# Turning the next pair's tiles ahead of the last two long bursts of an iteration of attention

## The edit

The two turns (fills 0 and 1) leave step 0 and take place in steps 24 and 28 of the iteration before, after the ring's items of that step and ahead of its long burst. The first iteration still makes its own turns. The remaining fills are set at even distances: fill 2 moves up to steps 1 to 3, fills 7 and 8 are issued in two steps instead of three and taken out one step earlier. Some steps of GpSimd's row work move (`NORM_GAIN_STEP`, `OUT_NORM_STEP`, `RESIDUAL_STEP`). In the eight-step units of the iterations with tiles, the turn of the maxima stands second in step k = 4 instead of third.

```diff
-PROJECTED = {(0, "start"): [(0, 0, 0, 6)], (0, "end"): [(1, 0, 0, 6)],
-             (2, "end"): [(2, 0, 0, 6)], (3, "mid"): [(2, 1, 0, 3)], (3, "end"): [(2, 1, 3, 6)]}
-for _fill in range(3, 9):
+PROJECTED = {}
+for _fill in range(2, 7):
     PROJECTED[4 * _fill - 7, "end"] = [(_fill, 0, 0, 4)]
     PROJECTED[4 * _fill - 6, "mid"] = [(_fill, 0, 4, 6)]
     PROJECTED[4 * _fill - 6, "end"] = [(_fill, 1, 0, 2)]
     PROJECTED[4 * _fill - 5, "mid"] = [(_fill, 1, 2, 4)]
     PROJECTED[4 * _fill - 5, "end"] = [(_fill, 1, 4, 6)]
+for _fill in (7, 8):
+    PROJECTED[4 * _fill - 7, "end"] = [(_fill, 0, 0, 4)]
+    PROJECTED[4 * _fill - 6, "mid"] = [(_fill, 0, 4, 6), (_fill, 1, 0, 2)]
+    PROJECTED[4 * _fill - 6, "end"] = [(_fill, 1, 2, 6)]
...
-EVACUATED = {0: 0, 1: 1, 2: 4, 3: 8, 4: 12, 5: 16, 6: 20, 7: 24, 8: 28, 9: 31}
+EVACUATED = {2: 4, 3: 8, 4: 12, 5: 16, 6: 20, 7: 23, 8: 27, 9: 31}
+NEXT_TURNED = {24: 0, 28: 1}
...
-RESIDUAL_STEP = {12: 0, 24: 1}
+RESIDUAL_STEP = {12: 0, 27: 1}
 NORM_SCALE_STEP = {15: 0, 20: 1}
-NORM_GAIN_STEP = {16: 0, 28: 1}
-OUT_NORM_STEP = {19: 0, 24: 1}
+NORM_GAIN_STEP = {16: 0, 24: 1}
+OUT_NORM_STEP = {19: 0, 20: 1}
...
             items = {4: [(8, 2, 0), (9, 2, 1), (10, 1, 16)], 5: [(11, 2, 2), (12, 2, 3)],
                      6: [(13, 2, 4), (14, 2, 5)], 7: [(15, 2, 6), (16, 2, 7)]}
+            if long:
+                items[4] = [(8, 2, 0), (9, 1, 16), (10, 2, 1)]
...
                                     if (fill, part, lo) == (8, 0, 0):
 
-                                        pe.wait_ge(tile_ev, 8 * (i + LEAD + 1 if tiles else PAIRS) + PAIR_BEFORE)
+                                        pe.wait_ge(tile_ev, (8 * (i + LEAD + 1) + (1 if more else 0) if tiles else 8 * PAIRS) + PAIR_BEFORE)
+                                    elif (fill, part, lo) == (9, 0, 0) and more:
+
+                                        pe.wait_ge(tile_ev, 8 * (i + LEAD + 1) + 2 + PAIR_BEFORE)
                                     out_part(pair, fill - 8, part, lo=lo, hi=hi)
 
+                        if first and step == 0:
+                            stage(LEAD, 0, 0)
...
+                        if more and step in NEXT_TURNED:
+                            a = NEXT_TURNED[step]
+                            if a == 1 and outs:
+
+                                pe.wait_ge(out_summed, 2 * pair + 1 + ONE)
+                            stage(i + LEAD + 1, a, 0)
...
-            iteration(0, True, False, first=True)
+            iteration(0, True, False, first=True, more=True)
             with pe.Fori(1, FIRST_OUTS) as i:
-                iteration(i, True, False)
+                iteration(i, True, False, more=True)
             with pe.Fori(FIRST_OUTS, LAST_TILES - 1) as i:
-                iteration(i, True, True)
+                iteration(i, True, True, more=True)
             iteration(LAST_TILES - 1, True, True)
...
-                    if fill in (0, 1):
-                        tile_high(i + LEAD, fill)
+                    if first and step < 2:
+                        tile_high(LEAD, step)
                     paired = tiles or (turning and s == 0)
                     exps(i, step, paired)
+                    if more and step - 1 in NEXT_TURNED:
+                        tile_high(i + LEAD + 1, NEXT_TURNED[step - 1])
...
                         ring(uses[:1])
-                        if tiles and fill in (0, 1):
-                            take(i + LEAD, fill)
+                        if first and step < 2:
+                            take(LEAD, step)
                         ring(uses[1:])
+                        if norms and step in NEXT_TURNED:
+                            take(i + LEAD + 1, NEXT_TURNED[step])
```

More of the change, by code:

```diff
@@ L75 @@
 OUT_HIGH_SHORT = {19: 0, 21: 1}
-V_STORE_STEP = {22: 0, 26: 1}
+V_STORE_STEP = {22: 0, 25: 1}
 RECIP_STEP = 9
@@ L329, in conditioned_attention, with ring_items @@
             11: (18, 20), 12: (20, 21), 13: (21, 23), 14: (23, 25)}
-        def ring_items(k):
+        def ring_items(k, long):
             if k < 4:
@@ L336, in ring_items, with ring_uses @@
                      6: [(13, 2, 4), (14, 2, 5)], 7: [(15, 2, 6), (16, 2, 7)]}
+            if long:
+                items[4] = [(8, 2, 0), (9, 1, 16), (10, 2, 1)]
             return items[k]
-        def ring_uses(i, s, k, last):
+        def ring_uses(i, s, k, last, long):
             uses = []
-            for pos, ahead, item in ring_items(k):
+            for pos, ahead, item in ring_items(k, long):
                 if last and s + ahead > 3:
@@ L375, in conditioned_attention @@
         FIN_BANK = [ps_st[:, 0, :], ps_st[:, 1, :], ps_st[:, 2, :], ps_a[:, 0, :], ps_a[:, 1, :], ps_w[:], ps_s[:], ps_o[:]]
-        RING_ALL = max(use[3] for s in range(4) for k in range(8) for use in ring_uses(LAST, s, k, True)) + 1
+        RING_ALL = max(use[3] for s in range(4) for k in range(8) for use in ring_uses(LAST, s, k, True, False)) + 1
         block = ctx.enter_context(nc.Block())
@@ L864, in _, with iteration @@
                 turned_scores(0, 0, 0, e)
-            def iteration(i, tiles, outs, first=False, last=False, turning=False):
+            def iteration(i, tiles, outs, first=False, last=False, turning=False, more=False):
                 pair = i - FIRST_OUTS
@@ L870, in iteration @@
                         step = 8 * s + k
-                        uses = ring_uses(i, s, k, last)
+                        uses = ring_uses(i, s, k, last, tiles)
                         def project(at):
@@ L883, in project @@
                                 if fill < 8 and tiles:
-                                    if fill == 0 and outs:
+                                    if (fill, part, lo) == (2, 0, 0) and outs:
                                         pe.wait_ge(out_summed, 2 * pair + ONE)
@@ L937, in iteration @@
                                 slab_sums(*(before if k == 1 else (i, s)), (k - 3) // 2 % 4)
+                        if first and step == 0:
+                            stage(LEAD, 1, 0)
                         project("end")
```

## The program it belongs to

```python
def _sln(h, w, ln_g, ln_b, Wg, bg, Wb, bb):
    mu = jnp.mean(h, axis=-1, keepdims=True)
    var = jnp.mean((h - mu) ** 2, axis=-1, keepdims=True)
    ln = (h - mu) / jnp.sqrt(var + EPS) * ln_g + ln_b
    gamma = (w @ Wg.T + bg)[:, None, :]
    beta = (w @ Wb.T + bb)[:, None, :]
    return gamma * ln + beta
...
h = _sln(hidden, w, ln_g, ln_b, Wg, bg, Wb, bb)
qkv = (h @ Wqkv.T + bqkv).reshape(B, N, num_heads, hd, 3)
q, k, v = ...
energy = jnp.einsum('bhqd,bhkd->bhqk', q, k)
att = jax.nn.softmax(energy, axis=-1) / D ** 0.5
out = jnp.einsum('bhqk,bhkd->bhqd', att, v)
out = jnp.moveaxis(out, 1, 2).reshape(B, N, D)
out = out @ Wp.T + bp
h1 = out + hidden
h2 = _sln(h1, w, ln_g, ln_b, Wg, bg, Wb, bb)
return h2 + h1
```

## Baseline

| | |
|---|---|
| time, median of 3 runs | 1467.14 us (1466.74 to 1469.93) |
| profiled execution | 1469.71 us, its span 1468.0 us |
| granted TensorE clock, mean | 0.982 |
| TensorE busy (matmuls) | 1379.9 us, 94% |
| VectorE busy | 923.3 us, 63% |
| ScalarE busy | 709.1 us, 48% |
| GpSimd busy | 835.6 us, 57% |
| half_max (L1273), VectorE | 1024 times, 688 ns each |

### Profiler output for the unedited kernel

How to read it: one execution, slowest core, us unless ns; L and a number is a source line. 1 busy time by engine, 2 the same in 40 slices (tenths; PEclk the granted TensorE clock), 3 DMA queues, 4 the chain that set the end, 5 groups by cost and what they waited for, 6 DMA issues and landing times.

```text
span 1468.0 us, 35895 instructions
## 1 busy us (share of the span) xinstructions
PE 1379.9 (94%) x11460; PEld 937.7 (64%) x11460; DVE 923.3 (63%) x1634; ACT 709.1 (48%) x1374; POOL 835.6 (57%) x691
## 2 busy tenths in 40 slices
PE   6898999999999999999999999999899999999994
PEld 4887766767675767667676767676455554545562
DVE  5345766676666767666666667666556666666635
ACT  4221455555555545455454555555454545454441
POOL 2443265656565778878687888876724141313635
PEclk9999899999999999999999999999899999999997
DMA  6567534333334544445454544435342423233221
GB/s 232 158 186 219 124 99 116 96 101 94 108 106 111 155 114 132 98 138 143 129 145 108 151 109 135 108 114 127 109 131 81 110 66 103 84 101 108 70 66 61
DMA packets 216705, 174.13 MB, mean 119 GB/s; under 512 B 105492, under 2 KB 186516, under 8 KB 216632
## 3 DMA queue, kind: packets, MB, share of 16 engines
q1 hardware_dynamic: 214456, 166.83, 42.2%
q0 software_dynamic: 1984, 6.29, 1.1%
q10 hardware_dynamic: 192, 0.07, 0.0%
HBM read 113.29 MB, written 58.51 MB: 117 GB/s over the span
## 4 chain that ended last, share of the span: by engine, by line
PE 75%; DVE 8%; issue 8%; POOL 4%; DMA 2%; SPq 1%; ACT 1%; POOLq 1%; DVEq 0%; ACTq 0%
PE ps_a L767 15%; PE ps_o L798 14%; PE ps_st L781 11%; PE ps_w L732 9%; PE ps_w L679 8%; PE ps_s L811 6%; DVE half_max L1273 5%; PE ps_s L823 3%; PE ps_st L732 3%; PE ps_w L845 1%; PE ps_w L721 1%; PE ps_a L761 1%; PE ps_s L732 1%; PE ps_o L679 1%; ACT p L1047 1%
## 5 line engine op out<-in xcount | busy, mean ns | idle before, releaser
L1273 DVE TENSOR_REDUCE half_max<-ps_a 128x1 f32<-128x512 f32 x1024 | 676.0, 688 | 407.4 <-PE ps_a L767 404.9
L1047 ACT ACTIVATE p<-ps_st 128x512 f32<-128x512 f32 x1024 | 575.9, 599 | 517.5 <-PE ps_st L781 505.2
L1544 POOL TENSOR_TENSOR p<-p 128x1024 f32<-128x1024 f32 x176 | 417.6, 2392 | 243.1 <-PE ps_o L798 242.9
L767 PE MATMUL ps_a<-k_stack,q_stack 96*128 96x512 f32 x1024 | 442.3, 433 | 14.4 <-DVE half_max L1273 9.6
L781 PE MATMUL ps_st<-q_stack,k_stack 98*128 98x512 f32 x1024 | 409.5, 402 | 9.7 <-ACT p L1047 9.7
L767 PEld LDWEIGHTS ps_a<-k_stack,q_stack 96*128 96x128 f32 x1024 | 193.5, 189 | 153.5 <-DVE half_max L1273 66.9
L798 PE MATMUL ps_o<-p,v_head 128*32 128x256 f32 x4096 | 255.4, 383 | 0.0
L781 PEld LDWEIGHTS ps_st<-q_stack,k_stack 98*128 98x128 f32 x1024 | 195.7, 192 | 43.8 <-ACT p L1047 21.5
L798 PEld LDWEIGHTS ps_o<-p,v_head 128*32 128x32 f32 x4096 | 125.3, 110 | 104.3 <-issue 30.3
L732 PEld LDWEIGHTS ps_w<-hT_s,wqkv_s 128*128 128x128 f32 x1056 | 155.0, 191 | 17.2
L732 PE MATMUL ps_w<-hT_s,wqkv_s 128*128 128x256 f32 x1056 | 159.1, 283 | 0.0
(11 more groups left out here) (167 smaller groups left out, 1034.5 us busy)
## 6 DMA issues: line engine op xcount, KB each, us to landing
qk_scratch<-qkT_s SPq DMA_DIRECT2D x108, 256.0 KB, 2.4
q_stack<-qk_scratch SPq DMA_DIRECT2D x192, 128.0 KB, 2.6
k_stack<-qk_scratch SPq DMA_DIRECT2D x192, 128.0 KB, 2.8
x_tile<-in_x SPq DMA_DIRECT2D x34, 256.0 KB, 5.0
gq_s<-gain_bias_scratch SPq DMA_DIRECT2D x16, 512.0 KB, 4.4
v_scratch<-v_parts SPq DMA_DIRECT2D x32, 256.0 KB, 3.3
v_head<-v_scratch SPq DMA_DIRECT2D x64, 128.0 KB, 2.1
att_scratch<-o_stage SPq DMA_DIRECT2D x240, 32.0 KB, 1.5
```

Of the source, the lines that this page charges most:

```text
L767: pe.matmul(ps_a[:, parity, :], q_stack[0:96, s, t * 128:(t + 1) * 128], k_stack[0:96, s, half * 512:(half + 1) * 512], start=True, stop=T ...
L1047: nc.scalar.activation(p32[:, k, e * 512:(e + 1) * 512], ps_st[:, ST_BANK[2 * k + e], :], ACT.Exp).then_inc(exp_done, 1)
L1273: V.tensor_reduce(half_max[:, s % 2, item:item + 1], ps_a[:, parity, :], AX.X, ALU.max).then_inc(a_used, 1)
L1544: G.tensor_tensor(p32[:, slot, :], p32[:, slot - 2, :], p32[:, slot, :], ALU.add).then_inc(pair_added, 1)
```

## On the chip

Run time stayed within half a per cent, down by 0.22%.

| | before | after |
|---|---|---|
| median of 20 runs | 1468.11 us (1465.90 to 1472.19) | 1465.59 us (1463.54 to 1469.55) |
| profiled execution, its span | 1469.71 us, 1468.0 us | 1469.55 us, 1467.9 us |
| mean granted clock of the profiled execution | 0.982 | 0.980 |
| TensorE / VectorE busy | 1379.9 / 923.3 us | 1392.5 / 919.5 us |
| ScalarE / GpSimd busy | 709.1 / 835.6 us | 711.9 / 835.1 us |

The ratio is 0.9978 (95% interval 0.9970 to 0.9987): 3.2 us less by the ratio, 2.5 us by the medians, where 7 us were forecast. The profiled execution of the changed kernel is the longest of its 20 runs, and its mean granted clock is the lowest of them. Its trace holds two falls of the clock that two later traces of the same kernel do not have; the other iterations can be read as they are.

A forecast was written before the change was run, and what follows sets the result against it. TensorE was taken to bound the iterations with tiles; gains of 5.7 and 1.8 us, a 1.9 us loss and at most 1 us for the order were summed to 7 us less, 1460 us (1453.5 to 1467 in 8 of 10).

The forecast's parts named there:

- the order of the ring items: Step k = 4, turn of the maxima in second place: changes nearly nothing, 1 us in all at most.
- The other terms of the forecast: Iterations with outputs 5.7 us gained over six, four without outputs 1.8 us gained, iteration 10 1.9 us lost.
- The step that failed: Ring items with the maxima turned second: third item still waits for the same reduction, so nearly nothing changes.
- The edge: Unit across the iteration's edge, with outputs: removing the turns and the first turn's wait gives 4.1 us back; 0.3 stays.
- The end of the iteration: Steps 23 to 28, with outputs: turns 1.3 us, waiting 0.5 us, steps 27 and 28 about 1.35 us; 3.15 lost.
- The rival of the prediction: VectorE's backlog before the bursts of steps 24 and 28 costs 1.2 us more per iteration: 1472 us; slower 0.11.
- Iterations without outputs: Four iterations with a smaller edge and no `out_sum`: about 0.45 us gained each, 1.8 us.
- Iteration 10: Turns nothing but has the denser fills: 1.9 us lost.
- the missed term: Cost of turning the maxima second in step k = 4; the forecast allowed 1 us in all at most.

## Looking back

### Why the prediction was wrong

**The main cause.** 7 us less were forecast, and the time fell by 2.5 us by the medians, 3.2 by the ratio. The change gives 7.7 us in iterations 0 to 10 by moving the turns of the tiles, and loses 5.3 us of them by turning the maxima second instead of third. Both figures are from traces, from the burst of step 8 of iteration 0 to the burst of step 0 of iteration 11, without falls of the clock: 858.5 us before, 850.8 with the tiles turned early and the maxima third, 856.1 with the whole change. The prediction put the order of the ring items at 1 us of gain at most. Alone, on the kernel before, that order cost 6.4 us in the trace and a ratio of 1.0055 (1.0038 to 1.0072) in time. The other terms of the forecast add up to 5.6 us of gain (5.7 and 1.8 less 1.9), and the move gave 7.7 in the trace.

**The step that failed.** It read: the third item still waits for the same reduction, so the order changes nearly nothing. The first half is right. In step k = 4 of a unit TensorE issues three ring items, two score products and the turn of the maxima, and in both orders the third has to wait until VectorE has reduced the first. What was left out is what stands behind this wait. With the turn third, the second score product is issued ahead of the wait, hidden in it, and behind it stand 0.27 us for the turn. With the turn second, the cheap instruction is hidden and the dear one stands behind the wait, 0.49 us: in a row its weights (0.19 us) are loaded during the product before it, here the load starts together with the product, in one case both at 736.45 us of the trace. Between the first product and the burst lie 1.52 us instead of 1.37. The stretch between bursts that ends so takes 10.08 us instead of 9.94, twice in each of the eleven iterations, and the stretch from step 0 to 4 has it too (10.15 against 10.03 in iterations with outputs, 10.07 against 9.94 in those without). The score product shows 0.23 to 0.24 us in the chain where it follows others; priced like that, the order looks free.

The Trainium skill, TensorE: Matmul & The Clock Gate, Part 1 (the HAM clock gate), gives a distance of about 216 ns between products of 512 columns back to back at 2.4 GHz. The chain here comes near it, with 0.23 to 0.24 us, weights being loaded for each product; the 0.49 us behind a wait is this trace's.

**The edge.** Forecast: 4.1 us back per iteration with outputs. With the turn of the maxima third, the two stretches across the edge (burst of step 28 to that of step 0, and on to that of step 4) fell from 12.32 to 9.98 and from 11.48 to 10.03 us, 3.8 us; with the whole change 3.7. This step held: the first turn no longer waits for `out_sum`, and the idle time of the turned scores behind ScalarE fell from 9.7 to 1.0 us in the whole span.

**The end of the iteration.** Forecast: 3.15 us lost ahead of the bursts of steps 24 and 28. Measured: the stretch to the burst of step 24 went from 9.49 to 10.54 and that to step 28 from 9.93 to 11.76 us, 2.9 us. `out_sum` stands ahead of the last reduction of step 28 as forecast, 776.54 ahead of 777.15 in the timeline of VectorE. The rival of the prediction, 1.2 us more of waiting here in each iteration, did not come. Net gain with the turn third 0.9 us per iteration, where 0.95 was forecast.

**Iterations without outputs.** Forecast: 0.45 us each. With the turn third they gave 0.9 (77.0 to 76.1): the two stretches across the edge fell from 8.89 to 7.85 and from 11.45 to 9.94 us, the two ahead of the bursts of steps 24 and 28 rose from 9.49 to 10.55 and from 8.30 to 8.87. Iteration 10, with the denser fills and no turns, lost 1.5 us, not 1.9. Here the forecast gain was too small. In all the move of the tiles gave 7.7 us where the terms say 5.6, and these 2.1 us hide a part of the missed term.

**What the times don't settle.** Within the change, the timed difference between the two orders is smaller than the traced one. Two comparisons, each on one chip, gave the changed kernel 1465.31 us and the same with the turn third 1464.04, and then 1464.96 against 1464.90; the ratios to the kernel before are 0.9976 against 0.9964 and 0.9971 against 0.9960. That is 1.6 to 1.8 us by the ratios, with overlapping intervals, where the stretches differ by 5.3. So it is the traces, and the time of the order alone on the kernel before, that show what the order costs. In the 13 executions with the turn third the mean granted clock was 0.981, in 18 of the changed kernel beside them 0.984. At the same clock of 0.986 the shortest executions took 1459.22 and 1461.77 us. An estimate from the list of runs: straight lines of time over clock through the 13 and the 18 executions fall by 0.7 and 0.9 us for each 0.001 of clock, and at 0.984 they lie at 1461.7 and 1465.2 us, 3.5 us apart. So a part of what the better order gives seems to go to a lower clock. In both traces with the turn third a fall was there in iteration 9 at the burst of step 28, 1.6 us each. The windows of the first of them:

```profile
925.00:935.00 10.00, 9.91 (x79) 6.75 (x80) 5.80 (x10) 5.36 (x11) 7.97 (x6) 1.00 0.43 96
935.00:937.00 2.00, 1.06 (x6) 0.48 (x6) 1.96 (x4) 1.13 (x2) 0.64 (x1) 1.00 0.00 0
937.00:939.00 2.00, 2.00 (x20) 0.91 (x22) 1.12 (x3) 0.60 (x1) 0.00 (x0) 0.53 0.01 2
939.00:941.00 2.00, 2.00 (x28) 1.02 (x24) 0.00 (x0) 0.00 (x0) 0.00 (x0) 0.62 0.01 2
941.00:943.00 2.00, 2.00 (x22) 1.26 (x14) 0.82 (x2) 0.59 (x2) 1.17 (x1) 1.00 0.00 0
```

The first number behind the window's length is TensorE's busy time, the third from the end the granted clock. TensorE was busy for 1.06 of 2.00 us ahead of the burst, the wait of step 28, and then had a granted clock of 0.53 and 0.62 over 4 us, mostly 1.2 GHz, the lower of its two levels. The changed kernel has the same wait in each iteration with outputs; of its three traces one shows the fall there, two don't. Why it comes in iteration 9 of one execution and not of another stays open, and so does whether the order of the items brings it on or it was chance in these 13 executions.

Nor is all of the measured gain located: iterations 0 to 10 account for 2.4 us, the ratios for 3.2 to 4.3. The rest lies before step 8 of iteration 0 or behind iteration 10, where traces of one kernel differ by more than this: 171.9, 172.9 and 176.2 us before, and 432.1, 431.9 and 434.0 us behind, in the three traces of the changed kernel. The one trace of the kernel before has 175.5 and 434.1 us.

### What to carry to other kernels

When an engine waits in the middle of a group of instructions, count what stands behind the wait at its price behind a wait (here 0.49 us for a product that costs 0.24 in a row) and what stands ahead as hidden; of several items, let the dearest go ahead of the wait and the cheapest behind it. An order that recurs in every unit of work outweighs a repair at the edge of an iteration: 0.14 us about three times an iteration took back, in the traces, two thirds of what the move of the tiles had won. Where a change has two parts, price and run each alone; the parts here had opposite signs.

### What was not expected of the hardware

A reordering of three instructions of TensorE in step k = 4 moved the whole kernel by 0.55% (0.38 to 0.72%) when done alone. And the mean granted clock in the run list differs between two programs that do the same work, 0.981 and 0.984, whatever brings it about. A fall shows in a trace as one burst of 4.09 us (934.71 to 938.80) instead of 2.73:

```profile
933.57 0.27 PE ps_a L765
933.84 0.87 PE ps_w L725 x4
934.71 1.86 PE ps_s L815 x16
936.58 2.23 PE ps_o L802 x32
938.80 0.43 PE ps_a L771
```

This is the chain of the second trace with the turn third; in the other iterations of it the two parts of a burst take 1.00 and 1.73 us.
